# Experts in the passes' program block, the last routing queued ahead of the shared tanhs, two applies of the last pass on ScalarE

## The chip, the cores and the metric

The kernel runs on one core of one Trainium2 chip. The metric is the device time of one execution in microseconds (us); times are given as the median of several runs. A core has five engines with a queue each: TensorE (PE in the rows, its weight loads PEld), VectorE (DVE), ScalarE (ACT), GpSimd (POOL) and SyncE (SP), which here only issues DMAs. A name with a q behind it (POOLq) is the engine's sequencer: waits, branches and other work that is no arithmetic. An engine takes its instructions in the order of its queue; engines wait for each other by semaphores.

## What is computed

Four layers on an input of 4 batches x 512 tokens x 256 channels, each as `x = x + layernorm(f(layernorm(x)))`: an attention with 32 heads; a gated feed-forward of 704 channels; a recurrent time mixing and a channel mixing (RWKV); and a mixture of 32 experts with 6 chosen per token, at most 96 tokens per expert, and one shared expert that all tokens take. The third layer normalises once on its own besides, so its input is normalised twice. The parts that the change touches, cut from the reference:

```python
x = x + _layernorm(_L1_attn_ref(_layernorm(x), ...))   # inside: h = layer_norm(x, ln1_w, ln1_b), then x + time mixing
...
logits = h @ gate_w.T
scores = jnp.sqrt(jax.nn.softplus(logits))
_, topk_idx = jax.lax.top_k(scores + bias[None, :], K)
...                                   # topk_w: the chosen scores, normed; pos: rank of the token in its expert
xb = jnp.zeros((E, CAP + 1, Hd), x.dtype).at[eid, pos].set(h_rep)
g = jnp.einsum('ech,eih->eci', xb, w_gate)
u = jnp.einsum('ech,eih->eci', xb, w_up)
yb = jnp.einsum('eci,ehi->ech', jax.nn.silu(g) * u, w_down)
...                                   # each token's 6 rows of yb, weighted and added
si = jnp.clip(jax.nn.silu(h @ sg.T) * (h @ su.T), -10.0, 10.0)
shared = si @ sd.T
return (routed + shared).reshape(B, S, Hd)
```

## The kernel before

The program has two blocks; at the end of a block all engines meet and go on together. The first block (line 2140) holds five calls of `iteration`, which overlap the projections, attention and the layers behind it of different batches, and `finish`, the last pass: feed-forward, time mixing, channel mixing and routing of batch 3, with the routing and shared expert of batch 2 worked in. The second block (line 2180, inside `experts_and_sum`) is the experts of all batches and the final normalising.

Routing writes each token's normalised row into its experts' tables in DRAM: GpSimd issues one indirect DMA per 128 tokens and choice (`put_rows`, line 1757; in the iterations line 981), each of them counting up `C_put`. Over the whole program that is 48 from the iterations and 48 from `finish`: 24 for batch 2 (routing 0 of `finish`) and 12 each for the two halves of batch 3 (routings 1 and 2). GpSimd waits for all 48 of `finish` as its last act in the first block. In the second block SyncE loads 96 rows per expert (line 2207), the experts run in groups of four, GpSimd adds each expert's rows into one of four accumulators in DRAM with an indirect DMA (line 2373, 32 of them), and SyncE loads the accumulators; VectorE, GpSimd and ScalarE norm the sum and add the residual (lines 2305 to 2386), and SyncE stores the output (line 2242).

`finish` works in two halves of 256 tokens, so that one half's VectorE work lies beside the other half's matmuls. The order on each engine is written out by hand, as a list of calls. What touches the change:

- `norm_twice(h)` on VectorE (line 1846): with mean and inverse deviation known it writes `z`, the input normed once, and `hB`, normed twice, two tiles of 128x256 each (four instructions through line 464). `hB` is then transposed on TensorE (`T2`), copied by ScalarE with weight and bias (line 1627) and mixed with its shifted self on VectorE (line 1860). `z` is needed again only in `time_out` (line 1942), when the time mixing's output is added to it.
- The inverse deviations come from GpSimd (`dev`, line 1738), which takes a power of -1/2.
- `route_start`, `route_root`, `route_choose`, `route_slots` are VectorE's part of a routing; ScalarE adds an exponential, a logarithm and a root (lines 1667, 1671, 1675), TensorE the ranks (`ranks`, lines 1550 and 1551). `route_slots` ends with the slot numbers `idx` (line 2056), for which the puts wait (`C_idx`).
- `shared_gate_up` (line 1558), `shared_tanh` (line 1679), `shared_hidden` (line 2061 on) and `shared_down` are the shared expert; on TensorE the ranks of routing 2 stand behind both halves' `shared_gate_up`.

Of the kernel before, what the change touches and what calls it, by code (L numbers as in the profile page):

```python
# [24 lines left out]
P = 128  # L25
# [91 lines left out]
def transformer(nc, a, d, out, later):  # L117

    with ExitStack() as ctx:
# [91 lines left out]
        ve2 = sb("ve2", [P, NT])  # L211
        rs2 = sb("rs2", [P, NT])
# [186 lines left out]
        B_up, B_kc, B_vc, B_rt = sem("B_up"), sem("B_kc"), sem("B_vc"), sem("B_rt")  # L399
        B_ex, B_kr, B_crt, B_st = sem("B_ex"), sem("B_kr"), sem("B_crt"), sem("B_st")  # L400
# [971 lines left out]
        def finish():  # L1372
# [47 lines left out]
            def tiles_of(h):  # L1420
                return range(2 * h, 2 * h + 2)
# [13 lines left out]
            @block.sync  # L1435
            def _(sp):
                def store_shared(sp, of, n):

                    for h in range(2):
                        sp.wait_ge(*B_sh.to(n + h + 1))  # L1440
                        sp.dma_start(d["acc"][0][of * T + H * h:of * T + H * h + H].rearrange("(j p) c -> p j c", p=P),
                                     hout[:, h, :].rearrange("p (j c) -> p j c", c=C)).then_inc(*(B_out if n else B_before).up(16))

                sp.wait_ge(*A_done.to(0))
                for group in range(NSLOT // 4):
                    load_experts(sp, group)
                store_shared(sp, b - 1, 0)
                sp.wait_ge(*B_x6.to(2))
                sp.dma_start(d["x6"][b * NT:(b + 1) * NT].rearrange("j p c -> p j c"), x3[:]).then_inc(*B_out.up(16))
                store_shared(sp, b, 2)  # L1450
                sp.wait_ge(*B_before.to(32))
                sp.wait_ge(*B_out.to(48))

# [163 lines left out]
            def _(act):  # L1617
# [46 lines left out]

                def route_exp(k):
                    act.wait_ge(*C_abs.to(k + 1))
                    act.activation(of_route(k, a1), of_route(k, a0), ACT.Exp, scale=-1.0).then_inc(*C_s.up(1))
# [34 lines left out]
                for g in range(8, NG):  # L1702
                    gate_tanh(g)
                transposed("T2", 0, LN1W, LN1B)
                mixed(0)
                exponents(0, range(4))
                transposed("T2", 1, LN1W, LN1B)
# [15 lines left out]
                shared_tanh("S", 0, th[0])  # L1723
                route_exp(2)
                shared_tanh("S", 1, th[1])
                route_log(2)
                route_root(2)
                act.wait_ge(*B_before.to(32))
# [4 lines left out]
            def _(pool):  # L1733
# [56 lines left out]
                pool.wait_ge(*C_put.to(16 * 2 * FULL))  # L1790

            @block.vector
            def _(dve):
# [52 lines left out]
                def norm_twice(h):  # L1846
# [3 lines left out]
                    norm_apply(dve, z, x3, mvB, rsB, tiles_of(h))  # L1850
                    dve.wait_ge(*B_rs.to(n + 1))
                    link(dve.tensor_tensor(rs2[:, at], rs2[:, at], rsB[:, at], ALU.mult))
                    norm_apply(dve, hB, x3, mvB, rs2, tiles_of(h)).then_inc(*B_h.up(1))
# [86 lines left out]
                def time_out(h):  # L1940
                    dve.wait_ge(*B_mm.to(made("WO", h)))
                    dve.tensor_tensor(two(z, h), two(z, h), tokens_of("WO", h), ALU.add).then_inc(*B_wo.up(1))
                    dve.wait_ge(*B_wo.to(h + 1))
                    seen_var["time", h] = variances(z, h)
# [187 lines left out]
                route_choose(2)  # L2132
                shared_hidden("S", 0, wkv[3][:, 0, cols(0)], th[0])
                route_slots(2)
# [12 lines left out]
        experts_and_sum(nc, a, d, out, ident, psum, tiles, experts_in, load_experts)  # L2147


def experts_and_sum(nc, a, d, out, ident, ps, tiles, e_in, load_experts):  # L2150
# [6 lines left out]
    with ExitStack() as ctx:  # L2157
# [22 lines left out]
        block = ctx.enter_context(nc.Block())  # L2180

# [178 lines left out]
        def _(pool):  # L2360
            pool.memset(mh, -0.5).then_inc(c_mh, 1)
            for e in range(E + NACC):
# [4 lines left out]
                if e < E:  # L2367
                    q, c = e % AHEAD, chain(e)
                    if puts(c, e):
# [6 lines left out]
                        compute_op=ALU.add).then_inc(e_put[c], 16)  # L2376
            pool.wait_ge(c_mh, 1)
# [80 lines left out]
```

## Time and profile before

| | us |
|---|---|
| median of 3 runs | 1149.73 (1148.34 to 1150.23) |
| the profiled execution: time | 1151.8 |
| the profiled execution: span | 1150.0 |
| busy in the span: TensorE, VectorE, GpSimd, ScalarE | 822.9, 709.9, 414.9, 369.2 |

The span is what the profile covers, from the first to the last instruction; the time of the same execution is 1.8 us longer. All rows below have their times from the span's start. No engine is busy throughout, so an engine's share says little; what counts is which engine or transfer the next step waits for in each stage. `finish` runs from about 835 us to 1025 us, the experts and the sum from 1033.6 us to the end.

### The profile page before, as it was taken

Reading aid. Unit: us, or ns where it says so; the run is one execution under the profiler, and the core shown is the slowest. Engines: PE = TensorE matmul, PEld = TensorE weight load, DVE = VectorE, ACT = ScalarE, POOL = GpSimd, SP = SyncE. Lnnn points to the kernel's source line nnn. Section 1 sums busy time; section 2 is a strip of 40 time slices with the busy share of each in tenths; the row PEclk is TensorE's granted clock in tenths of the full one; section 3 lists DMA queues with packets and bytes.
Section 4 is the critical chain, followed back from the end, with each engine's and each line's share of the span. In section 5 each row is a group of like instructions: output and inputs, shape, how many; then the busy total and the mean of one; then the engine's idle time right before and its main releaser. Section 6 shows DMA issues by size and latency. Waiting matters only on the chain. (4 is left out here: it accounts for less than half of the span.)

```text
span 1150.0 us, 12715 instructions
## 1 busy us (share of the span) xinstructions
PE 822.9 (72%) x4486; PEld 485.8 (42%) x4486; DVE 709.9 (62%) x1486; ACT 369.2 (32%) x587; POOL 414.9 (36%) x506
## 2 busy tenths in 40 slices
PE   5165882898969878789797888876998467318820
PEld 2132332444425743444356444433776356206610
DVE  5296015587686478967655788764477975503427
ACT  2001841212863132059330410872132222204512
POOL 2000520112671214547431163671303451444734
PEclk9698997899989989989898999997998779558965
DMA  2595115000011311101112000001061000009875
GB/s 73 173 321 196 38 62 130 6 1 5 28 38 48 103 56 37 55 15 37 48 57 84 19 25 10 28 29 63 15 252 64 1 1 1 19 22 266 160 212 184
DMA packets 75720, 85.72 MB, mean 75 GB/s; under 512 B 15333, under 2 KB 60384, under 8 KB 75652
## 3 DMA queue, kind: packets, MB, share of 16 engines
q1 hardware_dynamic: 66600, 76.98, 21.2%
q0 software_dynamic: 8192, 6.74, 3.2%
q10 hardware_dynamic: 864, 1.18, 0.3%
q8 instruction: 36, 0.59, 0.2%
q14 instruction: 28, 0.23, 0.1%
HBM read 43.10 MB, written 42.92 MB: 75 GB/s over the span
## 5 line engine op out<-in xcount | busy, mean ns | idle before, releaser
L1099 DVE TENSOR_REDUCE negmax<-psum 128x2 f32<-128x256 f32 (+3 forms) x256 | 193.4, 818 | 27.0 <-PE psum L690 25.3
L965 POOL TENSOR_SCALAR_AFFINE_SELECT probs<-probs 128x256 f32<-128x256 f32 x256 | 143.9, 587 | 173.5 <-ACT probs L850 171.0
L850 ACT ACTIVATE probs<-psum 128x1024 f32<-128x1024 f32 x128 | 125.0, 1039 | 217.9 <-PE psum L701 217.2
L688 PE MATMUL psum<-kst,qst 128*128 128x128 bf16 (+3 forms) x512 | 119.6, 306 | 61.4 <-DMA qst<-probs 36.4
L721 PE MATMUL psum<-probs,vaug 128*32 128x512 f32 (+3 forms) x1024 | 87.9, 489 | 26.7 <-POOL probs L965 19.4
L688 PEld LDWEIGHTS psum<-kst,qst 128*128 128x128 bf16 x512 | 50.4, 99 | 123.4 <-issue 55.1
L690 PE MATMUL psum<-causal,identb 128*128 128x128 bf16 x512 | 99.7, 223 | 0.0
L701 PE MATMUL psum<-qst,kst 128*128 128x512 bf16 (+2 forms) x384 | 75.8, 330 | 23.4 <-ACT probs L850 14.0
L948 POOL TENSOR_TENSOR rsB<-veB,mhalf 128x4 f32<-128x4 f32 (+1 forms) x25 | 21.5, 860 | 182.1 <-DVE veB L459 182.1
L721 PEld LDWEIGHTS psum<-probs,vaug 128*32 128x32 f32 x1024 | 33.6, 120 | 79.8 <-issue 54.6
L701 PEld LDWEIGHTS psum<-qst,kst 128*128 128x128 bf16 x384 | 31.5, 102 | 68.5 <-ACT probs L850 25.8
L690 PEld LDWEIGHTS psum<-causal,identb 128*128 128x128 bf16 x512 | 50.9, 99 | 19.0 <-issue 16.7
L2373 POOL DMA_INDIRECT acc_d<-wck,bb x32 | 45.5, 1421 | 35.7 <-ACT wck L2298 18.6
L1757 POOL DMA_INDIRECT slots_d<-routed,idx x48 | 50.3, 1048 | 22.1 <-issue 13.2
L973 POOL TENSOR_TENSOR big<-big,z 128x512 f32<-128x512 f32 (+1 forms) x18 | 22.8, 1269 | 87.0 <-ACT z L836 65.2
L981 POOL DMA_INDIRECT slots_d<-routed,idx x48 | 47.0, 980 | 13.8 <-issue 13.8
L596 PE MATMUL psum<-hBT,wgate 128*128 128x512 f32 (+1 forms) x72 | 43.3, 696 | 9.8 <-DVE big L1108 7.7
L627 PE MATMUL psum<-probs,wq 128*128 128x512 f32 (+1 forms) x96 | 46.0, 633 | 2.9 <-ACT probs L910 2.9
L586 PE MATMUL psum<-wkv,wck 128*128 128x512 f32 x96 | 44.0, 616 | 3.6 <-DVE wkv L1116 3.6
L1010 POOL TENSOR_TENSOR big<-big 128x512 f32<-128x512 f32 x24 | 26.5, 1106 | 53.1 <-ACT big L836 53.1
L608 PE MATMUL psum<-wdown,big 128*128 128x256 f32 x144 | 43.3, 417 | 2.7 <-POOL big L973 2.7
L621 PE MATMUL psum<-wcv,big 128*128 128x256 f32 x192 | 41.9, 379 | 0.0
(381 smaller groups left out, 1582.4 us busy)
## 6 DMA issues: line engine op xcount, KB each, us to landing
heads_d<-hout SPq DMA_DIRECT2D x32, 256.0 KB, 2.0
probs<-in_we SPq DMA_DIRECT2D x20, 384.0 KB, 5.9
acc_d<-x SPq DMA_DIRECT2D x3, 2176.0 KB, 16.9
qst<-probs SPq DMA_DIRECT2D x42, 128.0 KB
probs<-acc_d SPq DMA_DIRECT2D x7, 512.0 KB, 7.5
slots_d<-x SPq DMA_DIRECT2D x1, 3468.0 KB, 16.5
big<-slots_d SPq DMA_DIRECT2D x32, 96.4 KB, 5.0
kst<-probs SPq DMA_DIRECT2D x42, 64.0 KB
```

The lines of the kernel that those rows point to most:

```text
L586: ins = pe.matmul(to[0:rows, :], w[:, k, cols:cols + rows], src[:, k, :], start=(k == 0), stop=(k == kt - 1))
L627: ins = pe.matmul(psum[0:m, to, :], wq[:, k, w0:w0 + m], hAT[:, k, :], start=(k == 0), stop=(k == NC - 1))
L688: pe.matmul(psum[:, to, 0:(i + 1) * P], qst[:, j, i * P:(i + 1) * P], kst[:, par, j // 2, 0:(i + 1) * P], start=True, stop=True)
L690: ins = pe.matmul(psum[:, to, i * P:(i + 1) * P], identb[:], causal[:], start=False, stop=True, skip_group_check=True)
L701: ins = pe.matmul(pflat[:, at:at + T - i * P], kst[:, par, m // 2, i * P:(i + 1) * P], qst[:, m, i * P:T], start=True, stop=True)
L721: ins = pe.matmul(psum[32 * q:32 * q + 32, 5, i * P:T], vaug[:, i, g, :], probs[:, h % NPB, at:at + T - i * P], start=(i == 0), stop=True, ...
L850: act.activation(probs[:, at + par, 0:OWN], pflat[:, 1024 * par:1024 * par + OWN], ACT.Exp, scale=SCALE).then_inc(*sc_exp.up(1))
L965: pool.affine_select(out=blocks, in_=blocks, compare_op=ALU.is_ge, fill=0.0, base=0, pattern=[[0, 2], [1, P]], channel_multiplier=-1).then ...
L981: pool.indirect_dma_start(out=d["slots"], out_offset=bass.IndirectOffsetOnAxis(ap=idx[:, i * 8 + k:i * 8 + k + 1], axis=0), in_=routed[:, ...
L1099: dve.tensor_reduce(negmax[:, i, 2 * j:2 * j + 2], psum[:, to:to + 2, 0:(i + 1) * P], AX.X, ALU.max, negate=True).then_inc(*mx_rd.up(1))
L1757: pool.indirect_dma_start(out=d["slots"], out_offset=bass.IndirectOffsetOnAxis(ap=idx[:, i * 8 + k:i * 8 + k + 1], axis=0), in_=routed[:, ...
L2373: pool.indirect_dma_start(out=d["acc"][c], out_offset=bass.IndirectOffsetOnAxis(ap=idx[:, q:q + 1], axis=0), in_=ye[:, q, :], in_offset=No ...
```

## The change

- The experts no longer open a block of their own; `experts_and_sum` gets the passes' block and adds its instructions to the same program of each engine. The wait for the 48 puts goes from GpSimd's queue to SyncE's, behind its waits for its own stores and ahead of the first load of expert rows. GpSimd's memset of `mh` goes from the start of the experts to the end of the accumulating DMAs, since its place in memory is used by the passes.
- In ScalarE's queue of `finish` the two `shared_tanh` of the last batch go behind the exponential, logarithm and root of routing 2, and in VectorE's queue `route_slots(2)` goes ahead of the first `shared_hidden`.
- `norm_twice` on VectorE no longer applies the norms; it makes `mr2` and `mrB` (minus mean times inverse deviation, 128x2) and signals each; ScalarE applies both as scale and bias, `hB` first and then `z`, two tiles each. `time_out` gets a wait for `z`.

```diff
@@ finish, SyncE
                 sp.wait_ge(*B_before.to(32))
                 sp.wait_ge(*B_out.to(48))
+                sp.wait_ge(*C_put.to(16 * 2 * FULL))
@@ finish, ScalarE
+                def norm_apply_on(ready, out, src, scale, bias, h, count):
+
+                    act.wait_ge(*ready)
+                    for j in tiles_of(h):
+                        ins = act.activation(out[:, j, :], src[:, j, :], ACT.Identity, scale=scale[:, j:j + 1], bias=bias[:, j:j + 1])
+                    ins.then_inc(*count.up(1))
+
+                def norm_twice(h):
+                    norm_apply_on(B_mr.to(2 * h + 1), hB, x3, rs2, mr2, h, B_h)
+                    norm_apply_on(B_mr.to(2 * h + 2), z, x3, rsB, mrB, h, B_z)
+
@@ finish, ScalarE's order
                 for g in range(8, NG):
                     gate_tanh(g)
+                norm_twice(0)
                 transposed("T2", 0, LN1W, LN1B)
                 mixed(0)
                 exponents(0, range(4))
+                norm_twice(1)
                 transposed("T2", 1, LN1W, LN1B)
...
                 transposed("T4", 1)
-                shared_tanh("S", 0, th[0])
                 route_exp(2)
-                shared_tanh("S", 1, th[1])
                 route_log(2)
                 route_root(2)
+                shared_tanh("S", 0, th[0])
+                shared_tanh("S", 1, th[1])
@@ finish, GpSimd
                     put_rows(PART * (k - 1), PART * k)
-                pool.wait_ge(*C_put.to(16 * 2 * FULL))
@@ finish, VectorE
                     dve.wait_ge(*B_rs.to(n))
-                    norm_apply(dve, z, x3, mvB, rsB, tiles_of(h))
                     dve.wait_ge(*B_rs.to(n + 1))
                     link(dve.tensor_tensor(rs2[:, at], rs2[:, at], rsB[:, at], ALU.mult))
-                    norm_apply(dve, hB, x3, mvB, rs2, tiles_of(h)).then_inc(*B_h.up(1))
+                    dve.scalar_tensor_tensor(mr2[:, at], mvB[:, at, 0], -1.0, rs2[:, at], ALU.mult, ALU.mult).then_inc(*B_mr.up(1))
+                    dve.scalar_tensor_tensor(mrB[:, at], mvB[:, at, 0], -1.0, rsB[:, at], ALU.mult, ALU.mult).then_inc(*B_mr.up(1))
...
                     dve.wait_ge(*B_mm.to(made("WO", h)))
+                    dve.wait_ge(*B_z.to(h + 1))
...
                 route_choose(2)
+                route_slots(2)
                 shared_hidden("S", 0, wkv[3][:, 0, cols(0)], th[0])
-                route_slots(2)
                 shared_hidden("S", 1, wkv[3][:, 0, cols(1)], th[1])
@@ the program
-        experts_and_sum(nc, a, d, out, ident, psum, tiles, experts_in, load_experts)
+            experts_and_sum(nc, block, a, d, out, ident, psum, tiles, experts_in, load_experts)
...
-        block = ctx.enter_context(nc.Block())
@@ experts, GpSimd
-            pool.memset(mh, -0.5).then_inc(c_mh, 1)
             for e in range(E + NACC):
...
+            pool.memset(mh, -0.5).then_inc(c_mh, 1)
             pool.wait_ge(c_mh, 1)
```

## Rows read from the trace of the kernel before

**Rows 1.** Busy time by stage: stretch, its length, busy us (instructions) per engine, clock, DMA

```profile
931.00:951.00 20.00, 19.83 (x82) 16.75 (x82) 12.59 (x20) 4.01 (x7) 9.09 (x9) 0.87 0.01 1
...
1009.00:1025.00 16.00, 2.08 (x4) 1.18 (x4) 0.40 (x2) 0.60 (x1) 11.68 (x12) 0.50 0.12 34
```

**Rows 2.** Line 2140, the first block's end: ns shortest/median/longest, first and last start

```profile
L2140 POOLq COMPARE_BRANCH  x1: 41/41/41, 1025.3 to 1025.3; - x1
L2140 POOLq DRAIN  x1: 7908/7908/7908, 1025.5 to 1025.5; - x1
```

**Rows 3.** Timeline at the meeting: start, us, engine, line, operation [idle before it]

```profile
1023.16 0.97 POOL L1757 DMA_INDIRECT slots_d<-routed,idx  x1 [0.30 <-issue]
1033.61 3.63 SPq L2207 DMA_DIRECT2D big<-slots_d  x8
```

**Rows 4.** Line 2157, the second block's end, as in rows 2

```profile
L2157 POOLq DRAIN  x1: 5097/5097/5097, 1142.7 to 1142.7; - x1
...
L2157 SPq COMPARE_BRANCH  x1: 33/33/33, 1149.7 to 1149.7; - x1
```

**Rows 5.** Timeline, GpSimd's last addition

```profile
1142.78 2.37 POOL L2386 TENSOR_TENSOR qst<-qst,r 128x1024 f32<-128x1024 f32 x1 [1.17 <-ACT qst L2305]
```

**Rows 6.** The page's groups, GpSimd's indirect DMAs: busy us, mean ns, idle before

```profile
L2373 POOL DMA_INDIRECT acc_d<-wck,bb x32 | 45.5, 1421 | 35.7 <-ACT wck L2298 18.6
L1757 POOL DMA_INDIRECT slots_d<-routed,idx x48 | 50.3, 1048 | 22.1 <-issue 13.2
...
L981 POOL DMA_INDIRECT slots_d<-routed,idx x48 | 47.0, 980 | 13.8 <-issue 13.8
```

**Rows 7.** Timeline of routing 2, with the puts on both sides

```profile
987.82 1.04 POOL L1757 DMA_INDIRECT slots_d<-routed,idx  x1 [0.18 <-issue]
...
992.54 0.23 DVE L1987 SCALAR_TENSOR_TENSOR wkv<-lg 128x64 f32<-128x64 f32 x1
...
997.32 1.12 PE L1558 MATMUL psum<-hBT,wsu 128*128 128x256 f32 x4
...
1002.11 0.23 DVE L2014 TENSOR_TENSOR wkv<-wkv,biasr 128x64 f32<-128x64 f32 x1 [0.32 <-ACT wkv L1675]
...
1003.61 0.42 DVE L2025 TENSOR_TENSOR before<-before,wkv 128x32 bf16<-128x32 bf16 x2
...
1004.65 0.23 DVE L2033 SCALAR_TENSOR_TENSOR wkv<-wkv 128x64 f32<-128x64 f32 x1
...
1006.03 0.22 DVE L2042 TENSOR_TENSOR wkv<-psum,seen 128x64 f32<-128x64 f32 x1
...
1008.16 0.17 DVE L2056 CAST idx<-wkv 128x16 uint32<-128x16 f32 x1
...
1009.11 0.97 POOL L1757 DMA_INDIRECT slots_d<-routed,idx  x1 [6.20 <-DVE idx L2056]
```

**Rows 8.** Timeline of routing 1: its exponential and the start of choosing

```profile
973.02 0.26 ACT L1667 ACTIVATE wkv<-wkv 128x64 f32<-128x64 f32 x1 [4.18 <-DVE wkv L1987]
...
976.53 0.23 DVE L2014 TENSOR_TENSOR wkv<-wkv,biasr 128x64 f32<-128x64 f32 x1 [0.32 <-ACT wkv L1675]
```

**Rows 9.** Timeline around the applies of both halves, and an apply on ScalarE

```profile
876.93 0.86 DVE L464 TENSOR_SCALAR z<-x,mvB,rsB 128x256 f32<-128x256 f32 x2
...
878.71 1.11 PE L1472 MATMUL psum<-ident,hB 128*128 128x128 f32 x4 [3.72 <-DVE hB L464]
...
899.36 0.73 DVE L464 TENSOR_SCALAR z<-x,mvB,rsB 128x256 f32<-128x256 f32 x2
899.48 0.63 ACT L1653 ACTIVATE big<-big 128x512 f32<-128x512 f32 x1 [0.29 <-DVE big L1904]
...
900.85 0.68 DVE L1915 TENSOR_TENSOR wkv<-big,wkv 128x512 f32<-128x512 f32 x1
...
905.24 0.69 DVE L1860 TENSOR_TENSOR big<-hBT 128x512 f32<-128x512 f32 x1
...
1131.43 2.08 ACT L2305 ACTIVATE qst<-probs,hBT 128x256 f32<-128x256 f32 x4 [30.66 <-DVE hBT L2347]
```

More of the change, by code:

```diff
@@ L211, in transformer @@
         ve2 = sb("ve2", [P, NT])
+        mrB = sb("mrB", [P, NT])
+        mr2 = sb("mr2", [P, NT])
         rs2 = sb("rs2", [P, NT])
@@ L399, in transformer @@
         B_up, B_kc, B_vc, B_rt = sem("B_up"), sem("B_kc"), sem("B_vc"), sem("B_rt")
+        B_mr, B_z = sem("B_mr"), sem("B_z")
         B_ex, B_kr, B_crt, B_st = sem("B_ex"), sem("B_kr"), sem("B_crt"), sem("B_st")
@@ L2146, in transformer, with experts_and_sum @@
             finish()
-        experts_and_sum(nc, a, d, out, ident, psum, tiles, experts_in, load_experts)
-def experts_and_sum(nc, a, d, out, ident, ps, tiles, e_in, load_experts):
+            experts_and_sum(nc, block, a, d, out, ident, psum, tiles, experts_in, load_experts)
+def experts_and_sum(nc, block, a, d, out, ident, ps, tiles, e_in, load_experts):
     xs, xT, the, hid, hidT, wt, idx, ye, x6, we, acc = (tiles[n] for n in (
```

## The prediction, made before the change was run

> **What bounds the kernel now.** I read the chain of waits first, then the busy time by stage, then the two ends of the program blocks, then the timeline. The chain can be followed back from the end to SyncE's first load of expert rows at 1033.61 [rows 3] and no further: just ahead of it all engines meet. So the run falls into what ends in that meeting and what starts from it, and the change works on the first. The stages show where the time lies [rows 1]: TensorE is busy 19.83 of 20 us from 931 to 951; from 1009 to 1025 only GpSimd has much to do, 11.68 of 16 us, putting the last token rows into the expert tables. The last put is issued at 1023.16 [rows 3], and then comes a hole of one instruction [rows 2]: GpSimd has passed its wait for the rows at 1025.3 and spends 7.908 us in a DRAIN at the end of the block. After that the experts run as a closed stage, with VectorE and ScalarE normalising the sum at the end; nothing in it depends on when it starts, so I let it move as a whole.
>
> **The meeting.** The change puts the experts in the same block and gives SyncE the wait on the puts' semaphore, directly ahead of its loads. What is queued behind that wait is all of SyncE's expert work, which before waited for the meeting anyway. GpSimd passed the same wait at 1025.3; SyncE can load from about 1025.4 instead of 1033.61 [rows 2, 3]: 8.2 us. The memset moved to GpSimd's end has until the normalising, where GpSimd waits; nothing. TensorE, ScalarE and VectorE run ahead into the experts' program, whose first instructions wait for the loaded rows.
>
> **What the DRAIN was for.** Removing it is not free if the work it does remains. At the program's end GpSimd has another DRAIN [rows 4]: it starts at 1142.7 and takes 5.097 us, but GpSimd's last addition runs until 1142.78 + 2.37 = 1145.15 [rows 5]. So it works 1142.7 + 5.097 - 1145.15 = 2.65 us. Behind it lie 32 indirect DMAs of the experts, behind the first one 48 + 48 of the routing [rows 6]. 7.908 / 96 = 82 ns and 2.65 / 32 = 83 ns: one price per indirect DMA since the last DRAIN fits both. In the changed kernel one DRAIN has 128 behind it. 128 x 82.5 ns = 10.56 us, and the plain sum of the two, 7.91 + 2.65, says the same without any choice of unit. Today the second one ends at 1147.8, hidden behind the last output's landing at 1149.7 [rows 4]. With 10.56 us it would end at 1145.15 + 10.56 = 1155.7 in today's time, 6.0 us behind that landing. So I charge 6.0 us at the end. The bounds are 0 (the work was not tied to the DMAs, or is done meanwhile) and 6.0; I take the upper one, since two DRAINs three times apart in size agree on the price.
>
> The Trainium skill has a rule that speaks against any of this: "VectorE: DVE Perf Modes", section "The DRAIN you can't avoid", calls the DRAINs of a program's preamble and postamble a constant of some 12 ns on all engines. The row with 7.908 us differs [rows 2], and the measurement decides; by that rule the end would carry nothing, which is the first rival below.
>
> **The last routing ahead of the shared tanhs.** Today ScalarE takes tanh, exponential, tanh, logarithm, root; a tanh waits for TensorE's shared matmuls and the routing waits behind it. Now the three routing functions come first. VectorE hands over at 992.54 + 0.23 = 992.77 [rows 7]. The routing of the half before shows the undisturbed length: exponential at 973.02, choosing at 976.53, 3.51 us, its two table loads included [rows 8]. So choosing starts at 992.8 + 3.5 = 996.3 instead of 1002.11. The mask is ready 1.92 us on (1003.61 + 0.42 - 1002.11), at 998.2; the rank matmuls stand in TensorE's queue behind the shared ones, which end at 997.32 + 1.12 = 998.44, so ranks come at about 998.8. VectorE ends its own choosing 2.77 us after its start, at 999.1, and goes straight on to the slots, now ahead of the shared hidden half: 1008.33 - 1006.03 = 2.30 us, slot numbers at 1001.4 instead of 1008.33 [rows 7]. That is 6.9 us, but GpSimd can't use all of it: its twelve earlier puts start at 987.82 and follow each other every (1023.16 - 1009.11) / 11 = 1.28 us, so the thirteenth can't come before 1003.2. Today GpSimd sat idle for 6.20 us and put it at 1009.11 [rows 3, 7]. Gain 1009.11 - 1003.2 = 5.9 us, with 1.0 us to spare (slots to put took 1009.11 - 1008.33 = 0.8). The tanhs' table load and the shared halves move behind the slots, where twelve puts of 1.28 us each run that nothing but the experts waits for: free, as long as they and their two stores fit into those 15 us.
>
> **Two applies on ScalarE.** For each half VectorE drops four instructions (one pair 0.86 or 0.73 us, the other about as long) and gains two tiny ones of about 0.2 us each. In the second half VectorE went from 899.36 to 900.85 over this [rows 9], 1.49 us; three tiny instructions make 0.6: 0.9 us gained on VectorE, which has the work in hand there until TensorE's long run begins at 931. ScalarE pays 4 x 0.52 = 2.08 us [rows 9], and the first two stand on the way to the transposes: it ends its exponential at 899.48 + 0.63 = 900.11, applies until 901.2, against about 900.9 on VectorE, whose next instruction starts at 900.85. That is 0.3 us later, covered by VectorE, which turns to the transposed half only at 905.24 - 0.9 = 904.3. The other pair runs while TensorE transposes (1.11 us). In the first half the transposes start at 878.71, right after the apply; with only two tiny instructions ahead (from 876.93 + 0.4) and 1.04 us on ScalarE they start at 878.4: 0.2 us, which TensorE's queue passes on to the down projection. The added wait for z stands ahead of the sum with the time mixing's output, which comes a whole time mixing later; it holds nothing. Sum 1.1 us, bounds -0.3 (the ScalarE path shows, cover gone) and 1.6. Against it the Trainium skill, "ScalarE: Activation LUTs", section "Rules for kernel authors", puts additions and multiplications on VectorE; the rows agree on the price (1.04 against 0.73 us a pair), and by price alone the sum would be 0.3 us worse, but here the engine with the work in hand is the other one.
>
> **Sum.** 8.2 + 5.9 + 1.1 = 15.2 us by which the experts start and end earlier; 6.0 us of them given back to the last DRAIN: 9.2 us. The profiled execution has a span of 1150.0 and a time of 1151.8; it would become 1140.8 and 1142.6. The median of the runs is 1149.73, 2.1 below that execution's time; on it the same difference gives 1140.5.
>
> **The rivals.**
> *The DRAIN's work doesn't come back.* Then the end is the last landing, 15.2 us earlier: 1134.5. For it: only two DRAINs are there, and two points fit many laws; work put off could be done in GpSimd's idle time among the experts. Against it: GpSimd idled for most of the run before the first DRAIN too, with 48 of its 96 DMAs long landed, and it still cost 82 ns each. Chance 0.24; a part of it only, between the two times, 0.05.
> *The routing closes less.* If the ranks or the slots come over 1.0 us later than worked out (TensorE at the lower clock in the shared matmuls, a table load that I place wrongly), each further us costs one; with nothing gained it is 1140.5 + 5.9 = 1146.4. Against it: every duration has its own row in the same half. Chance 0.07.
> *GpSimd's queue gets slow without the emptying, and the kernel slower than before.* Place: the 32 accumulating DMAs, 1.42 us each to issue [rows 6]. They would come with 96 others not yet cleared away. From 9.2 / 32 = 0.29 us more on each, if all of it shows, the gain is gone; at 0.4 us the time is 1140.5 + 12.8 = 1153.3. Against it: the puts of the second group of 48 cost 1.05 us in the mean and 0.97 when nothing disturbs them, against 0.98 of the first, so they did not grow over 96 [rows 3, 6]. Chance 0.06.
>
> **How the numbers follow.** The forecast has a chance of 0.58 and its own range from 1139.5 to 1142.5 (the applies' bounds and half a microsecond either way for the start of the loads). The range goes down to the first rival less 1 us and up to a little of the second: 1133.5 to 1143.0. Faster by over 0.2% (2.3 us, about what a measurement of this kernel can tell from no change) holds the forecast, the first rival and most of the second: 0.91; within it 0.03; slower 0.06.
>
> **What would show it.** No DRAIN on GpSimd between the puts and the experts; the first load at about 1018.4; 24 puts without a gap; the first expert row stage otherwise as long as now. The last output landing near 1134.5, and a single DRAIN of GpSimd working about 10.6 us past its last addition, to about 1140.5. If that DRAIN is short, the first rival holds; if it is long but the landing is later than 1136, the routing or the applies fell short; if the accumulating DMAs take longer than 1.42 us each, the third.

## The result, and the profile after the change

The changed kernel took 1129.38 us in the median of 4 runs (1128.05 to 1133.96), the kernel before beside it 1149.84 (1148.34 to 1150.23): a ratio of 0.9832, 95% interval 0.9803 to 0.986. A second series gave 1133.82 (1127.70 to 1134.89) against 1149.16 and 0.986 (0.9823 to 0.9896). The profiled execution has a span of 1127.7 us and a time of 1129.43. The forecast of 1140.5 and its range from 1133.5 missed the first median; the sign was right, the gain about twice as large.

The traces are compared by stretches, because stages that the change doesn't touch scatter by several us from run to run. Three landmarks on SyncE serve: its third store of `x_d<-x`, at the end of the pass before the last; its fourth, late in the last pass; and its first load `big<-slots_d` for the experts. In the profile after:

```profile
836.48 0.38 SPq L554 DMA_DIRECT2D x_d<-x  x1
...
976.02 0.36 SPq L1452 DMA_DIRECT2D x_d<-x  x1
...
1007.70 0.97 POOL L1774 DMA_INDIRECT slots_d<-routed,idx  x1 [0.30 <-issue]
1010.05 2.21 SPq L2222 DMA_DIRECT2D big<-slots_d  x5
```

From the third store to the first load it takes 1010.05 - 836.48 = 173.57 us; before it took 1033.61 - 842.58 = 191.03. The part that the change touches is 17.46 us shorter. The other 6.10 us by which the first load is earlier than that (842.58 - 836.48) arose ahead of the last pass, in unchanged code: a second execution of the same kernel reached that store at 842.25. So of the 20.5 us between the medians about 17.5 are put down to the change, and the rest to what unchanged stages happened to save; the second series, with 15.3 us between its medians, scatters to the other side of 17.5.

The last two rows above answer [rows 3]: from last put to first load 2.35 us instead of 10.45. No DRAIN stands between them. GpSimd's only one in the last block, with its last addition, answers [rows 4, 5]:

```profile
1120.41 2.38 POOL L2401 TENSOR_TENSOR qst<-qst,r 128x1024 f32<-128x1024 f32 x1 [1.16 <-ACT qst L2320]
```

```profile
L2157 POOLq DRAIN  x1: 5128/5128/5128, 1120.4 to 1120.4; - x1
L2157 SPq COMPARE_BRANCH  x1: 33/33/33, 1127.3 to 1127.3; - x1
```

It takes 5.128 us, as long as before (5.097), although 128 indirect DMAs stand behind it and not 32. Less the addition it works 2.74 us, ends at 1125.5, and the last output lands at 1127.3 behind it. The 6.0 us that I charged here don't appear.

The last routing on the timeline, to be read against [rows 7, 8]: GpSimd's first put of the later half, VectorE's hand-over, ScalarE's exponential, the start of choosing, TensorE's ranks, the slot numbers, and the puts around the thirteenth.

```profile
978.22 1.04 POOL L1774 DMA_INDIRECT slots_d<-routed,idx  x1 [0.18 <-issue]
...
982.94 0.22 DVE L2004 SCALAR_TENSOR_TENSOR wkv<-lg 128x64 f32<-128x64 f32 x1
...
983.20 0.26 ACT L1682 ACTIVATE wkv<-wkv 128x64 f32<-128x64 f32 x1 [1.22 <-DVE wkv L2004]
...
986.83 0.23 DVE L2031 TENSOR_TENSOR wkv<-wkv,biasr 128x64 f32<-128x64 f32 x1 [0.32 <-ACT wkv L1690]
...
989.02 0.22 PE L1554 MATMUL psum<-before,trib 128*128 128x96 bf16 x1 [0.17 <-DVE before L2042]
...
991.98 0.17 DVE L2073 CAST idx<-wkv 128x16 uint32<-128x16 f32 x1
...
993.63 0.98 POOL L1774 DMA_INDIRECT slots_d<-routed,idx  x1 [0.30 <-issue]
```

Choosing starts 3.63 us after the exponential. The slot numbers are there at 992.15, 1.5 us ahead of the thirteenth put at 993.63 (the last row), which follows the twelfth after the usual 0.30 us. GpSimd's idle time of 6.20 us is gone.

The applies, to be read against [rows 9]: first half (ScalarE's first pair, TensorE's transposes and the down projection behind them), then the tiny instructions of the second half and VectorE's next work.

```profile
871.21 1.09 ACT L1673 ACTIVATE hB<-x,mr,rs 128x256 f32<-128x256 f32 x2 [1.81 <-DVE mr L1868]
...
872.35 1.11 PE L1476 MATMUL psum<-ident,hB 128*128 128x128 f32 x4 [3.46 <-ACT hB L1673]
...
873.25 6.93 PE L1497 MATMUL psum<-wdown,big 128*128 128x256 f32 x24
...
891.27 0.15 DVE L1867 TENSOR_TENSOR rs<-rs,rsB 128x2 f32<-128x2 f32 x1
891.46 0.16 DVE L1868 SCALAR_TENSOR_TENSOR mr<-mvB,rs 128x2 f32<-128x2 f32 x1
891.54 0.15 DVE L1869 SCALAR_TENSOR_TENSOR mrB<-mvB,rsB 128x2 f32<-128x2 f32 x1
891.61 0.68 DVE L1931 TENSOR_TENSOR wkv<-big,wkv 128x512 f32<-128x512 f32 x1
```

TensorE's pause ahead of the transposes shrank from 3.72 to 3.46 us, as worked out. Not worked out was the next instruction: the down projection took 8.46 us before, and 6.93 now. Before:

```profile
879.81 8.46 PE L1493 MATMUL psum<-wdown,big 128*128 128x256 f32 x24
```

The granted clock shows why; these are stretches from the transposes on, in the kernel before and then after (start:end, length, busy us per engine PE, PEld, DVE, ACT, POOL, then the clock, DMA share, GB/s):

```profile
878.71:881.00 2.29, 2.29 (x7) 1.72 (x8) 1.14 (x4) 1.02 (x2) 1.68 (x3) 0.50 0.03 0
881.00:883.00 2.00, 2.00 (x7) 1.55 (x6) 1.97 (x5) 0.00 (x0) 1.66 (x2) 0.50 0.02 0
883.00:884.40 1.40, 1.40 (x5) 0.66 (x3) 1.10 (x3) 0.00 (x0) 1.13 (x1) 0.50 0.02 0
884.40:888.20 3.80, 3.80 (x15) 2.59 (x15) 0.00 (x0) 0.00 (x0) 1.12 (x2) 0.94 0.02 3
```

```profile
872.35:874.00 1.65, 1.65 (x6) 1.56 (x7) 0.00 (x0) 1.43 (x4) 1.34 (x2) 0.50 0.02 2
874.00:876.00 2.00, 2.00 (x8) 1.61 (x8) 1.41 (x3) 0.52 (x2) 1.39 (x3) 0.68 0.02 0
876.00:880.10 4.10, 4.10 (x17) 2.58 (x15) 1.77 (x5) 0.00 (x0) 2.89 (x3) 1.00 0.03 3
```

TensorE leaves the pause at 0.50 (the 1.2 GHz level) both times. Before, it stays there until 884.4, 5.7 us after its first transpose; now it is at 1.00 from 876.0, 3.65 us after it.

### The profile page after: what moved, and what is told of

The parts are those of the page before. It is cut to its first block, busy times and chain, and to the rows that moved or that the text cites. A ratio compares the mean times of both kernels' runs of the same rounds, so it can differ in the third digit from the quotient of the medians.

```text
span 1127.7 us, 12710 instructions
## 1 busy us (share of the span) xinstructions
PE 815.6 (72%) x4486; PEld 482.2 (43%) x4486; DVE 707.3 (63%) x1482; ACT 373.4 (33%) x595; POOL 416.2 (37%) x506
## 4 chain that ended last, share of the span: by engine, by line
PE 37%; DVE 30%; POOL 9%; ACT 8%; DMA 6%; issue 6%; SPq 3%; ACTq 1%; POOLq 0%; DVEq 0%
DVE negmax L1102 12%; PE psum L589 7%; PE psum L724 5%; PE psum L599 4%; POOL probs L968 4%; PE psum L624 3%; ACT probs L853 3%; PE psum L630 3%; DMA acc_d<-wck,bb 2%; DVE stB L451 2%; DVE hB L467 2%; PE psum L704 2%; PE psum L611 2%; POOL rsB L951 2%; PE psum L1516 2%
## 5 line engine op out<-in xcount | busy, mean ns | idle before, releaser
L691 PE MATMUL psum<-kst,qst 128*128 128x128 bf16 (+3 forms) x512 | 119.5, 306 | 61.8 <-DMA qst<-probs 36.7
L724 PE MATMUL psum<-probs,vaug 128*32 128x512 f32 (+3 forms) x1024 | 87.1, 485 | 25.7 <-POOL probs L968 20.5
L2387 POOL DMA_INDIRECT acc_d<-wck,bb x32 | 46.6, 1456 | 37.1 <-ACT wck L2313 20.1
## 6 DMA issues: line engine op xcount, KB each, us to landing
acc_d<-x SPq DMA_DIRECT2D x3, 2176.0 KB, 17.4
```

The costliest lines, as they stand in the source:

```text
L691: pe.matmul(psum[:, to, 0:(i + 1) * P], qst[:, j, i * P:(i + 1) * P], kst[:, par, j // 2, 0:(i + 1) * P], start=True, stop=True)
L724: ins = pe.matmul(psum[32 * q:32 * q + 32, 5, i * P:T], vaug[:, i, g, :], probs[:, h % NPB, at:at + T - i * P], start=(i == 0), stop=True, ...
```

## The experiments

Each kernel is the kernel before, or the changed one, with the edit shown. The first five were timed over several executions; of each of the others there is one, so they are read by durations and stretches and not by their times. The stretches of all the kernels on which the sum rests, in us (load to end is from the first expert load to the end of the span):

| kernel | third to fourth store | third store to first load | load to end |
|---|---|---|---|
| before | 143.04 | 191.03 | 116.39 |
| joined only | 143.02 | 182.94 | 117.48 |
| DRAIN left out only | 143.02 | 183.08 | 118.05 |
| route order only | 143.02 | 185.15 | 117.84 |
| applies only | 139.75 | 187.78 | 117.45 |
| changed kernel | 139.54 | 173.57 | 117.65 |
| changed kernel, second execution | 139.55 | 173.56 | 117.29 |
| changed, DRAIN behind the puts | 139.56 | 173.58 | 116.97 |
| changed, pause 3.88 | 142.63 | 176.69 | 119.5 |
| changed, pause 4.04 | 142.72 | 176.77 | 117.8 |

### One part alone

The join alone:

```
+                sp.wait_ge(*C_put.to(16 * 2 * FULL))
...
-                pool.wait_ge(*C_put.to(16 * 2 * FULL))
...
-        experts_and_sum(nc, a, d, out, ident, psum, tiles, experts_in, load_experts)
+            experts_and_sum(nc, block, a, d, out, ident, psum, tiles, experts_in, load_experts)
...
-        block = ctx.enter_context(nc.Block())
```

> Only the experts joined to the first block: SyncE waits for the puts, the memset of mh moves. By the recorded prediction (the DRAIN's work comes back at the end): 8.2 us less by the meeting, 6.0 us back, so 2.2 us less than before, with a last DRAIN of some 10.6 us behind GpSimd's last addition. By the first rival (it does not come back): 8.2 us less, last DRAIN 2.7 us. If the program's other stages also become faster by being built as one block (the changed kernel gained 6 us before its last pass), up to 8 us more.

Measured: 1142.30 (1136.09 to 1148.12, 10 runs) against 1149.16, a ratio of 0.9928 (0.9898 to 0.9959). The first load comes 8.09 us earlier (191.03 to 182.94), and nothing is given back at the end: GpSimd's last DRAIN takes 5.123 us here too.

The route order alone:

```
-                shared_tanh("S", 0, th[0])
                 route_exp(2)
-                shared_tanh("S", 1, th[1])
                 route_log(2)
                 route_root(2)
+                shared_tanh("S", 0, th[0])
+                shared_tanh("S", 1, th[1])
...
-                shared_hidden("S", 0, wkv[3][:, 0, cols(0)], th[0])
                 route_slots(2)
+                shared_hidden("S", 0, wkv[3][:, 0, cols(0)], th[0])
```

> Only the last routing ahead of the shared tanhs, two blocks as before. The recorded prediction: the second twelve puts follow the first without a gap, 5.9 us less. If the routing closes less: 0 to 5. The stages before 980 us should be as in the kernel before; where they are not, the difference is not the change's.

Measured: 1144.67 (1138.61 to 1148.39, 10 runs), 0.9957 (0.9932 to 0.9983). The stretch is 5.88 us shorter.

The applies alone (the edit of the diff above, nothing else):

```
-                    norm_apply(dve, z, x3, mvB, rsB, tiles_of(h))
...
-                    norm_apply(dve, hB, x3, mvB, rs2, tiles_of(h)).then_inc(*B_h.up(1))
+                    dve.scalar_tensor_tensor(mr2[:, at], mvB[:, at, 0], -1.0, rs2[:, at], ALU.mult, ALU.mult).then_inc(*B_mr.up(1))
+                    dve.scalar_tensor_tensor(mrB[:, at], mvB[:, at, 0], -1.0, rsB[:, at], ALU.mult, ALU.mult).then_inc(*B_mr.up(1))
```

> Only the two applies on ScalarE, two blocks as before. The recorded prediction: 1.1 us less, between -0.3 and 1.6. If the changed kernel's shorter down projection (6.9 against 8.5 us) comes with it, up to 1.5 us more. If the 6 us before the last pass come with the applies' code, about 8.

Measured: 1146.41 (1138.34 to 1148.47, 10 runs), 0.9966 (0.9942 to 0.999). The stretch between the two stores is 3.29 us shorter, three times what I worked out. The three parts add up: 8.09 + 5.88 + 3.25 (third store to first load) = 17.22 against 17.46 for all of them together.

The changed kernel once more, unedited, for the scatter:

> The changed kernel once more, unchanged, for a second profile and more times. If the 6 us that it gained ahead of its last pass are the program's own, the profile shows the same stage starts within some tenths and the times lie near 1129 again. If they come from the execution (a load that lands early, the granted clock), the profile shows other stage starts and the times scatter from 1128 to 1135 around some 1132.

Measured: 1133.82, as told above; both stretches agree with the first execution to 0.01 us. All eight runs of the changed kernel lie between 1127.70 and 1134.89 with a median of 1131.6.

### What the DRAIN does

The kernel before, with two blocks and the meeting, but no DRAIN at the end of the first:

```
-        with nc.Block() as block:
+        with nc.Block(no_gpsimd_drain=True) as block:
```

> The kernel before, its engines still meeting between the blocks, but without GpSimd's DRAIN ahead of that meeting. If the DRAIN alone makes the hole, the first load of expert rows goes out some 2.5 us behind the last put instead of 10.45, and the time falls by 7.9 us; if the meeting has a price of its own, the load comes later than that by it. If the DRAIN's work is needed and done by another instruction, the hole stays or comes back among the accumulating DMAs.

Measured: 1143.05 (1142.26 to 1144.55, 4 runs) against 1151.94, 0.9922 (0.9893 to 0.9951). Line 2140 on GpSimd's queue, and the timeline across the meeting:

```profile
L2140 POOLq COMPARE_BRANCH  x1: 41/41/41, 1023.2 to 1023.2; - x1
```

```profile
1021.03 0.97 POOL L1757 DMA_INDIRECT slots_d<-routed,idx  x1 [0.30 <-issue]
1023.55 2.69 SPq L2207 DMA_DIRECT2D big<-slots_d  x6
```

From the last put to the first load 2.52 us, with the meeting of all engines in it; 2.35 without one. So the meeting itself costs 0.2 us and the hole in the kernel before was the DRAIN.

Four kernels add DRAINs to the changed kernel. The first puts one behind the last landed put, where nobody waits for GpSimd:

```
+                pool.wait_ge(*C_put.to(16 * 2 * FULL))
+                pool.drain()
```

> The changed kernel with the wait for the puts and a DRAIN put back into GpSimd's queue behind the puts, where nobody waits for it. A price per DMA, by fresh DMAs, or for the first DRAIN: it takes 7.9 us again, beside SyncE's loads, with GpSimd's first accumulating DMA some 14 us behind the last landing; no change of time.

```profile
L1808 POOLq DRAIN  x1: 7913/7913/7913, 1014.2 to 1014.2; - x1
...
L2159 POOLq DRAIN  x1: 5099/5099/5099, 1124.1 to 1124.1; - x1
```

The same 7.9 us, and the stretches are those of the changed kernel: off the path it costs nothing. The second has it later, directly ahead of the first accumulating DMA:

```
+                    if e == 0:
+                        pool.drain()
```

> The changed kernel with a DRAIN just ahead of the first accumulating DMA, some 15 us behind the last put, on the path of the experts. If the DRAIN's time is only what is still under way some 9 us after the last put, it takes next to nothing (under 0.3 us). If 7.9 us is the price of the puts behind it whenever it comes, or of the program's first DRAIN, it takes 7.9 us and the accumulating DMAs start that much later.

```profile
L2388 POOLq DRAIN  x1: 7913/7913/7913, 1025.3 to 1025.3; - x1
```

It starts 15 us after the last put at 1009.97, and GpSimd idled in between: the work doesn't do itself while the engine is idle. And here it stands in the way: from the first load to the end it takes 124.5 us instead of 117.3 to 117.7. The third has three, behind 72 DMAs, behind 24 more, and behind the 32 accumulating ones:

```
                 squares(6, 7)
+                pool.drain()
...
+                pool.wait_ge(*C_put.to(16 * 2 * FULL))
+                pool.drain()
...
+            pool.drain()
             pool.memset(mh, -0.5).then_inc(c_mh, 1)
```

> The changed kernel with three DRAINs in GpSimd's queue: behind the squares of the second half (72 indirect DMAs before it, the last some 25 us ago), behind the landed last puts (24 more), and behind the last accumulating DMA (32 more). By a price of 82 ns per DMA since the last DRAIN: 5.9, 2.0 and 2.6 us. By what is under way shortly after puts: near 0 beyond the squares' own end, 7.9, and an unknown for the accumulating ones. By a price of the first DRAIN: 7.9, then little.

```profile
L1802 POOLq DRAIN  x1: 8743/8743/8743, 957.2 to 957.2; - x1
...
L1809 POOLq DRAIN  x1: 2009/2009/2009, 1017.1 to 1017.1; - x1
...
L2394 POOLq DRAIN  x1: 2656/2656/2656, 1102.7 to 1102.7; - x1
...
L2160 POOLq DRAIN  x1: 2487/2487/2487, 1128.4 to 1128.4; - x1
```

The first waits for GpSimd's squares until 959.96 and works 957.2 + 8.743 - 959.96 = 5.98 us, 83 ns for each of 72. The others: 2009 / 24 = 84 ns, 2656 / 32 = 83 ns, and the last, with no indirect DMA behind it, 0.1 us past the addition's 2.38. So the price per DMA on which the charge rested is confirmed at 24, 32 and 72 DMAs, and above at 96. And yet 128 without a DRAIN end in 2.74 us. Four more kernels look for the place where 96 of them went; each has one DRAIN, ahead of the 9th, 17th or 25th accumulating DMA or behind the last:

```
+                    if e == 8:
+                        pool.drain()
                     pool.indirect_dma_start(
```

> Kernel: the changed one, with a DRAIN on GpSimd ahead of the ninth accumulating DMA, so with 104 indirect DMAs behind it since the program's start. Open is why the changed kernel's one DRAIN, with 128 behind it, works only 2.74 us, where 83 ns each would make 10.6. Theory A (the price is forgiven at the end of the program only, whatever the count): this DRAIN takes 104 x 83 ns = 8.6 us. Theory B (past 96 a count starts anew, or 96 are cleared by the first accumulating DMAs): 8 x 83 ns = 0.7 us. Theory C (the clearing comes at some count between 105 and 127): 8.6 us here, and little in the kernels with 112 or 120. The last DRAIN has 24 behind it: 2.38 us of addition and 24 x 83 ns = 2.0 us, 4.4 us in all. Where the long DRAIN stands in GpSimd's way the experts' sums wait, so the time is some us above the changed kernel's.

> Kernel: the changed one, with a DRAIN on GpSimd ahead of the seventeenth accumulating DMA, 112 indirect DMAs behind it. Theory A (forgiven only at the program's end): 112 x 83 ns = 9.3 us. Theory B (a count anew from 96): 16 x 83 ns = 1.3 us. Theory C (cleared at a count between 105 and 127): 9.3 us if that count is above 112, otherwise about 1.3 us or less. Last DRAIN: 2.38 + 16 x 83 ns = 3.7 us.

> Kernel: the changed one, with a DRAIN on GpSimd ahead of the twenty-fifth accumulating DMA, 120 indirect DMAs behind it. Theory A: 120 x 83 ns = 10.0 us. Theory B: 24 x 83 ns = 2.0 us. Theory C: 10.0 us if the count is above 120, otherwise about 2.0 us or less. Last DRAIN: 2.38 + 8 x 83 ns = 3.0 us.

> Kernel: the changed one, with a DRAIN on GpSimd directly behind the last accumulating DMA, 128 indirect DMAs behind it, ahead of the work of the normalising and not at the program's end. Theory A (forgiven only at the program's end): 128 x 83 ns = 10.6 us. Theories B and C (96 cleared earlier): 32 x 83 ns = 2.7 us. The last DRAIN then has none behind it: 2.38 + 0.1 = 2.5 us. Time: about as the changed kernel with B and C, up to some us above it with A.

These DRAINs, in that order, one kernel each:

```profile
L2388 POOLq DRAIN  x1: 8854/8854/8854, 1044.6 to 1044.6; - x1
```

```profile
L2388 POOLq DRAIN  x1: 7603/7603/7603, 1057.6 to 1057.6; - x1
```

```profile
L2388 POOLq DRAIN  x1: 2959/2959/2959, 1073.1 to 1073.1; - x1
```

```profile
L2391 POOLq DRAIN  x1: 2682/2682/2682, 1101.4 to 1101.4; - x1
```

At 83 ns that is 107, 92, 36 and 32 DMAs, where 104, 112, 120 and 128 were issued. Nothing is cleared at 104, so no count starts anew at 96 (theory B falls), and 96 are gone well before the program's end (theory A falls). It is theory C, though not with one sharp step: some 20 gone at 112, 84 at 120, 96 at 128.

GpSimd's timeline shows where this begins. ScalarE makes the rows of four experts in one go, and GpSimd then adds them. Here are ScalarE's four outputs and the thirteenth accumulating DMA, the 109th indirect DMA of the program, in the kernel before (with a DRAIN behind the 96 puts) and in the changed kernel:

```profile
1069.35 1.76 ACT L2298 ACTIVATE wck<-psum,bb 96x256 f32<-96x256 f32 x4
1070.68 1.43 POOL L2373 DMA_INDIRECT acc_d<-wck,bb  x1 [0.89 <-ACT wck L2298]
```

```profile
1045.39 1.76 ACT L2313 ACTIVATE wck<-psum,bb 96x256 f32<-96x256 f32 x4
1047.90 1.43 POOL L2387 DMA_INDIRECT acc_d<-wck,bb  x1 [1.85 <-ACT wck L2313]
```

From the start of ScalarE's four outputs to this DMA it takes 1.33 us before and 2.51 now. The same 2.51 or 2.52 us stand in all nine kernels that reach their 109th indirect DMA without a DRAIN, and 1.33 to 1.40 in the eight that had one behind the puts or ahead of the first accumulating DMA (in the kernel with its DRAIN ahead of the ninth, GpSimd is still behind ScalarE at this place and tells nothing). So GpSimd halts for some 1.2 us there, though the view puts the wait down to ScalarE. Most of the clearing shows no halt of its own: from the 17th to the 24th accumulating DMA, where the count falls from 92 to 36, the changed kernel's gaps are 0.30 us but for one of 0.46, which ends with ScalarE's output.

Two kernels ask whether the number does it or the accumulating DMAs: 16 or 24 of an early stage's puts are made twice, and the DRAIN stands behind the last landed put with no accumulating DMA behind it.

```
                         if first == 0 and not again:
                             pool.wait_ge(*C_idx.to(1))
+                            if attend == 2:
+                                put_rows(0, 24, True)
+                                pool.wait_ge(*C_put.to(16 * 24))
```

> Kernel: the changed one, with 16 of the first 24 puts made twice (the same rows to the same places, the first time ahead of the others), and a DRAIN on GpSimd behind the last landed puts, where nobody waits for it: 112 puts and no accumulating DMA behind it. Theory N (the number since the last DRAIN counts): 7.6 us, as with 96 puts and 16 accumulating DMAs. Theory K (the accumulating DMAs clear the puts): 112 x 83 ns = 9.3 us. The last DRAIN has 32 behind it: 5.1 us with the addition under either. The time tells nothing here: the puts made twice hold up GpSimd in an early stage.

> Kernel: the changed one, with 24 puts made twice and the same DRAIN behind the last landed puts: 120 puts and no accumulating DMA behind it. Theory N: 3.0 us, as with 96 puts and 24 accumulating DMAs. Theory K: 120 x 83 ns = 10.0 us. The last DRAIN has 32 behind it: 5.1 us with the addition under either.

With 112 puts, and then with 120; of the latter also three puts on GpSimd's timeline:

```profile
L1811 POOLq DRAIN  x1: 9220/9220/9220, 1040.5 to 1040.5; - x1
```

```profile
L1811 POOLq DRAIN  x1: 645/645/645, 1049.8 to 1049.8; - x1
```

```profile
1034.79 0.97 POOL L1777 DMA_INDIRECT slots_d<-routed,idx  x1 [0.30 <-issue]
1036.07 0.98 POOL L1777 DMA_INDIRECT slots_d<-routed,idx  x1 [0.30 <-issue]
1039.96 0.98 POOL L1777 DMA_INDIRECT slots_d<-routed,idx  x1 [2.92 <-issue]
```

112 puts cost 9.22 us, 82 ns each, which theory N had at 7.6. 120 cost 0.645 us, the price of 8, which theory K had at 10.0 and theory N at 3.0. Puts alone are cleared too, so the accumulating DMAs are not needed for it. But the two kinds don't go alike: at 112 none of the puts is gone and some 20 of the mixture, at 120 the puts are down to 8 and the mixture to 36. Whether the number of DMAs sets the point or what they carry is not shown. With puts the clearing is one halt: behind the 113th put GpSimd halts for 2.92 us instead of 0.30, and the DRAIN after it finds only 8. With this halt of 2.6 us 112 are gone, which in a DRAIN cost 9.2. It moved the first load by as much: 176.26 us from the third store instead of 173.57.

### What the shorter pause does

Two kernels give TensorE's pause back and leave the rest of the change: ScalarE makes a part of `z` ahead of the applies that the transposes wait for (64 columns, then all 256 of the first tile; they are left out of the later apply).

```
                 def norm_twice(h):
+                    if h == 0:
+                        act.wait_ge(*B_mr.to(2))
+                        act.activation(z[:, 0, 0:64], x3[:, 0, 0:64], ACT.Identity, scale=rsB[:, 0:1], bias=mrB[:, 0:1])
                     norm_apply_on(B_mr.to(2 * h + 1), hB, x3, rs2, mr2, h, B_h)
```

> Kernel: the changed one, but in the first half ScalarE makes a quarter of z's first tile (64 of 256 columns) ahead of the applies that the transposes wait for, so TensorE's pause ahead of them becomes about 3.46 + 0.35 = 3.8 us, as long as in the kernel before (3.72). Theory P (the length of the pause decides when the granted clock comes back): the down projection takes 8.4 us again. Theory O (something else in the applies shortens it): 6.9 us, and the stage is only 0.35 us longer. From the store of the mixture's input to that of the last pass's output 139.55 us in the changed kernel: 141.4 under P, 139.9 under O.

> Kernel: the changed one, but ScalarE makes the whole first tile of z ahead of the applies that the transposes wait for; TensorE's pause becomes about 3.46 + 0.55 = 4.0 us. Theory P (the length of the pause decides): the down projection takes 8.4 us or more, and the same stretch between the two stores about 141.6 us. Theory O (something else in the applies shortens it): 6.9 us and 140.1.

TensorE's timeline in the first and in the second:

```profile
879.36 1.11 PE L1476 MATMUL psum<-ident,hB 128*128 128x128 f32 x4 [3.88 <-ACT hB L1675]
880.26 8.36 PE L1497 MATMUL psum<-wdown,big 128*128 128x256 f32 x24
```

```profile
876.63 1.12 PE L1476 MATMUL psum<-ident,hB 128*128 128x128 f32 x4 [4.04 <-ACT hB L1675]
877.54 8.30 PE L1497 MATMUL psum<-wdown,big 128*128 128x256 f32 x24
```

Theory P holds: with a pause of 3.88 or 4.04 us the down projection takes 8.3 to 8.4 us again. All 18 profiles fall on one side or the other: 3.46 to 3.48 us of pause with 6.92 to 7.07 us of projection, 3.72 and more with 8.30 to 8.46. The stretch between the stores grew by 3.1 us, more than the expected 1.85 to 2.1. In both kernels most of the rest is again the clock: later in the pass the output projection of the time mixing (line 1516) had waited 2.02 and 2.05 us instead of 1.10 and took 2.92 and 2.97 us instead of 1.99, in stretches with a granted clock of 0.66 and 0.65. So with the pause at 3.88 or 4.04 us, a little longer than the 3.72 of the kernel before, the applies keep 0.4 or 0.3 us of their 3.5 (143.04 before, 142.63 and 142.72 here): most of what the move gained came by way of the clock.

## Why the prediction was wrong, point by point

**The meeting: right.** 8.2 us forecast, 8.09 measured with the join alone and 7.95 with the DRAIN alone left out. The price was put on the DRAIN and not on the meeting, and that is where it is: the meeting without it costs 0.2 us.

**What the DRAIN was for: the step that failed.** It said that one price per indirect DMA fits both DRAINs, and that 128 behind one would cost 10.56 us, or "the plain sum of the two". The price was right (82 to 84 ns at 24, 32, 72, 96 and 112 DMAs). The sum was not: a little above 100 the DMAs begin to be cleared in another way. With puts alone it was one halt of 2.6 us behind the 113th; in the changed kernel it begins with a halt of 1.2 us ahead of the 109th, and at the end 96 of the 128 no longer count, which leaves 2.74 us, covered by the last landing as before. The 6.0 us of the sum were 0. My two rows lay at 32 and 96, on the near side of that; extending the line to 128 was the error, and "two DRAINs three times apart in size agree" was no reason for a count that neither had reached. I had given the rival in which the work doesn't come back 0.24, and it was this one, though not by its reason: idle time alone does none of the work (the DRAIN 15 us after the last put still took 7.913 us). Without the charge the sum would have been 1134.5.

What the clearing costs the time of the changed kernel I can only bound. The halt of 1.2 us is in GpSimd's queue; how much of it reaches the end is not told from zero. From the first load to the end the seven kernels without an earlier DRAIN (joined, DRAIN left out, changed twice, DRAIN behind the adds, both pauses) take 117.8 us in the mean, from 116.8 to 119.5; seven with one (before, route order, applies, DRAIN behind the puts, three DRAINs, 112 and 120 puts) take 117.3, from 116.4 to 118.4. Why a DRAIN among the accumulating DMAs finds the work going away by and by (92, 36, 32), while among puts it goes at once, stays open; so does what sets the number.

The rule of the Trainium skill weighed in the prediction ("VectorE: DVE Perf Modes", section "The DRAIN you can't avoid", a constant of some 12 ns) would have given the right end for the wrong reason: GpSimd's DRAINs here took from 0.1 us of work with nothing behind them to 9.2 us with 112 DMAs. The page speaks of the preamble and postamble; these stand at the ends of the kernel's own blocks, or where a kernel above puts them.

**The last routing: right.** 5.9 us forecast, 5.88 measured. Its steps too: 3.63 us from the exponential to choosing (3.51 forecast), ranks 5.86 us after the hand-over (989.02 - 983.16; 6.0 forecast), slot numbers 1.5 us ahead of the thirteenth put (1.8 forecast, of which 0.8 was kept for the way from slots to put, so 0.7 to spare where 1.0 was forecast). The covers held: the shared halves and their stores fit beside the puts.

**The applies: the direction right, the size a third.** 1.1 us forecast, 3.3 to 3.5 measured, outside the bounds of -0.3 and 1.6. The transposes start 0.26 us earlier, as the step said (0.2; its own rows give 878.71 - 878.4 = 0.3). That "TensorE's queue passes on" this much to the down projection was wrong: behind a pause of 3.46 us the full clock came back earlier than behind 3.72, and the projection shrank by 1.5 us; the pause kernels show that it is the pause. In the second half the three tiny instructions took 0.34 us (891.27 to 891.61), not 0.6, so VectorE gained 1.15 and not 0.9. The last 0.36 us appear between the time mixing's output projection and the next transposes; what saves them is not shown. The bounds counted the instructions at their durations and held TensorE's speed for fixed; it wasn't. These shares are places where the time was saved, and not what each edit is worth alone: with the pause given back VectorE's gain is still there, but TensorE then waits longer ahead of the output projection and comes out of that wait at the lower clock, which takes 0.9 us of it back. Against the rule of the Trainium skill that I cited with it ("ScalarE: Activation LUTs", section "Rules for kernel authors", additions and multiplications on VectorE) the measurement decides for this place: the pair costs more on ScalarE (1.09 us here), and moving it gained 3.3, most of it by the shorter pause.

**The third rival** (accumulating DMAs that get slower) did not occur, but for the one halt of 1.2 us: 29 of the 32 still take 1.41 to 1.45 us. The group's mean is 1456 ns against 1421, mostly from two long ones near the end (2.36 and 1.68), and single ones of 2.0 to 2.4 us occur in the kernels with a DRAIN as well:

```profile
L2387 POOL DMA_INDIRECT acc_d<-wck,bb x32 | 46.6, 1456 | 37.1 <-ACT wck L2313 20.1
```

**The sum.** With the parts as measured it is 8.1 + 5.9 + 3.4 = 17.4 us and, as far as can be told, nothing given back: 1149.73 - 17.4 = 1132.3, against 1131.6 in the median of the eight runs. The range ended at 1133.5 because it took in the first rival less 1 us; both errors pointed the same way, and the first series lay 2.2 us below the median of both, which is scatter and no step's doing. The median of both lies below the range too: the first rival's 1134.5 less the 2.3 us that the applies gained beyond their term is 1132.2.

## What to carry to other kernels

A cost that is deferred and not removed has to be priced at the count that it will have, and two points below that count are no evidence of a straight line beyond them: give the rival in which the law ends there its own weight. A DRAIN on GpSimd at the end of a block costs by the indirect DMAs behind it; join the blocks, or put the DRAIN where nobody waits for the engine, where it cost nothing here. Where TensorE comes out of a pause at the lower clock, a quarter of a microsecond of the pause can be worth six times that in the matmuls behind it (1.5 us here, between pauses of 3.48 and 3.72 us), so look at the granted clock of the next stretch before an edit ahead of it is priced by its own instructions.

## What the runs showed of the hardware

- GpSimd's DRAIN works 82 to 84 ns for each indirect DMA issued since the last one, however long ago they landed: 2.01 us at 24, 2.66 at 32, 5.98 at 72, 7.91 at 96, 9.22 at 112, 0.1 at none.
- With 96 puts and 12 accumulating DMAs behind them and no DRAIN, GpSimd halted for some 1.2 us ahead of the next (2.51 us from the start of ScalarE's four outputs instead of 1.33); later DRAINs then worked for 92 at 112, 36 at 120 and 32 at 128.
- With 120 puts and no DRAIN, GpSimd halted once, behind the 113th, for 2.6 us more than usual; the DRAIN behind the 120th then worked 0.645 us.
- The down projection took 6.9 to 7.1 us behind a pause of 3.46 to 3.48 us and 8.3 to 8.5 us behind one of 3.72 to 4.04; the granted clock was at 1.00 again 3.65 us after the first transpose in the one case, and still 0.50 up to 5.7 us after it in the other.
